# The inverse of the softmax totals and the scaling of the mix matrices, moved to GpSimd

## The edit

The reciprocal on VectorE and the two scalings on ScalarE are gone. GpSimd raises the two totals to the power -1 and scales the mix matrix twice, in its slot s between the mask of slot s + 2 and the row scaling of slot s + 3. It also releases `scores_free`, at its wait for the sums. `total` and `cut8` have four buffers instead of two (the other places of `cut8` and the semaphore `inv_ready` are left out of the diff). `normalise_mix` was called at the head of the background step "softmax" on ScalarE, before the exponentials of slot s + 1.

```diff
@@ -248,10 +248,11 @@
         k_rows = sb("k_rows", [P, N])
 
         top8 = sb("top8", [P, 2, 2, 8])
-        cut8 = sb("cut8", [P, 2, 2, 8])
+        cut8 = sb("cut8", [P, 4, 2, 8])
         neg_max = sb("neg_max", [P, 2, 2])
-        total = sb("total", [P, 2, 2])
+        total = sb("total", [P, 4, 2])
         inv_total = sb("inv_total", [P, 2, 2])
+        minus_one = sb("minus_one", [P, 2])
 
         halo = edge_hi[32:32 + 3 * C, 0:TT * D].rearrange("p (t d) -> p t d", t=TT)
         halo_w = edge_lo[32:32 + 3 * C]
@@ -567,6 +567,7 @@
                                          base=0, pattern=[[-1, P]], channel_multiplier=1))
                 pool.sem_inc(ident_ready, 1)
                 chain(pool.memset(power[:], -0.5))
+                chain(pool.memset(minus_one[:], -1.0))
                 for e in range(2):
                     chain(pool.memset(head_sel[DH * e:DH * e + DH, 2 + e:3 + e], 1.0))
 
@@ -630,6 +631,19 @@
                     pool.tensor_tensor(own, own, future[:], ALU.subtract if negated(order[s]) else ALU.add).then_inc(scores_ready, 1)
 
 
+            def divide_mix(s, order):
+                summed = [k for k in range(2) if plan(2 * order[s] + k)[0] != "all"]
+
+                pool.wait_ge(exp_ready, tally(exp_ready, 2))
+                if summed:
+
+                    pool.wait_ge(sum_step, tally(sum_step, len(summed)))
+                pool.sem_inc(scores_free, 1)
+                chain(pool.tensor_tensor(inv_total[:, s % 2, :], total[:, s % 4, :], minus_one[:], ALU.pow))
+                for k in range(2):
+                    pool.tensor_scalar(mix_n[:, s % 2, k, :], post_mix[:], inv_total[:, s % 2, k:k + 1], 1.0, ALU.mult, ALU.mult
+                                       ).then_inc(mix_ready, 1)
+
             def scale_rows(s, order):
                 r = s % 2
                 n = cols(2 * order[s] + 1)
@@ -657,6 +671,7 @@
                     return
                 if s + AHEAD < NP or not last:
                     mask_future(*later(s, AHEAD, order))
+                divide_mix(s, order)
                 if s + AHEAD + 1 < NP or not last:
                     scale_rows(*later(s, AHEAD + 1, order))
 
@@ -1188,14 +1203,7 @@
                     kind = plan(b)[0]
                     act.activation(probs[:, s % 2, k, 0:n], scores[:, s % 4, k, 0:n], ACT.Exp,
                                    bias=neg_max[:, s % 2, k:k + 1], scale=-1.0 if negated(order[s]) else 1.0,
-                                   accum_out=total[:, s % 2, k:k + 1] if kind == "all" else None).then_inc(exp_ready, 1)
-
-
-            def normalise_mix(s, order):
-
-                act.wait_ge(inv_ready, tally(inv_ready))
-                for k in range(2):
-                    act.mul(mix_n[:, s % 2, k, :], post_mix[:], inv_total[:, s % 2, k:k + 1]).then_inc(mix_ready, 1)
+                                   accum_out=total[:, s % 4, k:k + 1] if kind == "all" else None).then_inc(exp_ready, 1)
 
 
             def copy_probs(s, order):
@@ -1288,7 +1296,6 @@
                     act.wait_ge(x_used, tally(x_used))
                     act.dma_start(x_in[:], x[i + 1].rearrange("c (t p) d -> p c t d", p=P)).then_inc(x_here, 16)
                 if step == "softmax":
-                    normalise_mix(at["slot"], at["order"])
                     if at["more"]:
                         exponentials(*later(at["slot"], 1, at["order"]))
                 if step in ("dots1", "dots0") and (lo == 0 or i is None and step == "dots0"):
@@ -1519,18 +1526,10 @@
 
                     dve.wait_ge(block_step[k], tally(block_step[k]))
                     pr = probs[:, s % 2, k, 0:n]
-                    dve.scalar_tensor_tensor(out=pr, in0=scores[:, s % 4, k, 0:n], scalar=cut8[:, s % 2, k, at:at + 1], in1=pr,
+                    dve.scalar_tensor_tensor(out=pr, in0=scores[:, s % 4, k, 0:n], scalar=cut8[:, s % 4, k, at:at + 1], in1=pr,
                                              op0=ALU.is_ge if kind == "top" else ALU.is_le, op1=ALU.mult,
-                                             accum_out=total[:, s % 2, k:k + 1]).then_inc(sum_step, 1)
-
-
-            def give_inverse(s, order):
-                summed = [k for k in range(2) if plan(2 * order[s] + k)[0] != "all"]
-                if summed:
-
-                    dve.wait_ge(sum_step, tally(sum_step, len(summed)))
-                dve.reciprocal(inv_total[:, s % 2, :], total[:, s % 2, :]).then_inc(inv_ready, 1)
-                dve.sem_inc(scores_free, 1)
+                                             accum_out=total[:, s % 4, k:k + 1]).then_inc(sum_step, 1)
+
 
             def core(s, order, first, last):
                 new = (0, order) if s is None else later(s, 1, order)
@@ -1542,8 +1541,6 @@
                 if more:
                     give_max(*new)
                     start_cut(*new)
-                if s is not None:
-                    give_inverse(s, order)
                 if more:
                     find_cut(*new)
```

More of the change, by code:

```diff
@@ L351, in vit_layer @@
         exp_ready = sem("exp_ready")
-        inv_ready = sem("inv_ready")
         mix_ready = sem("mix_ready")
@@ L1487, in start_cut @@
                     if plans[k][0] == "low":
-                        dve.max(cut8[:, s % 2, k, :], src[k]).then_inc(block_step[k], 1)
+                        dve.max(cut8[:, s % 4, k, :], src[k]).then_inc(block_step[k], 1)
                     elif plans[k][0] == "top":
@@ L1499, in find_cut @@
                             dve.wait_ge(block_step[k], tally(block_step[k]))
-                            dve.match_replace(wrk[k], cut8[:, s % 2, k, :], src[k] if r == 1 else wrk[k], TAKEN
+                            dve.match_replace(wrk[k], cut8[:, s % 4, k, :], src[k] if r == 1 else wrk[k], TAKEN
                                               ).then_inc(block_step[k], 1)
@@ L1505, in find_cut @@
                             dve.wait_ge(block_step[k], tally(block_step[k]))
-                            dve.max(cut8[:, s % 2, k, :], wrk[k]).then_inc(block_step[k], 1)
+                            dve.max(cut8[:, s % 4, k, :], wrk[k]).then_inc(block_step[k], 1)
             def cut_and_sum(s, order):
```

## The computation

```python
edge = sqrt(square(conv(gray(x), scharr))).sum(1) / 2      # h, one 256x256 map per image
...
q, k = l2norm(q), l2norm(k)
dots = einsum('bhid,bhjd->bhij', q, k) * 10.0
dots = einsum('hg,bgij->bhij', W_pre_th, dots)             # mixes the heads
dots = where(causal, mask_value, dots)
vk = top_k(dots, 64)[0][..., -1:]
dots = where(dots < vk, mask_value, dots)
attn = softmax(dots)
attn = einsum('hg,bgij->bhij', W_post_th, attn)            # mixes the heads again
out = einsum('bhij,bhjd->bhid', attn, v) * head_scale
h = h + (out * sigmoid(x @ Wg + bg)) @ Wo
h = h + relu(layernorm(h) @ w1 + b1) @ w2 + b2
```

## The kernel as it stood

| | |
|---|---|
| time, median of 3 runs | 566.77 us (565.67 to 568.47) |
| the profiled execution | 566.59 us, span 564.9 us on its slowest core, 558.9 us on its fastest |
| TensorE matmul (PE) | 472.1 us busy, 84% |
| VectorE (DVE) | 446.2 us, 79% |
| ScalarE (ACT) | 292.6 us, 52% |
| GpSimd (POOL) | 181.7 us, 32% |
| granted TensorE clock | 0.889 of full speed on the slowest core |

### Profiler output for the unedited kernel

The page is one execution under the profiler, slowest core; times in us unless marked ns, Lnnn a source line. Parts: engine busy times, 40 slices in busy tenths (PEclk is TensorE's granted clock), DMA queues, the critical chain, the costliest instruction groups (busy, mean ns, idle before and its releaser), DMA issues. The chain is left out here.

```text
span 564.9 us, 9981 instructions; the slowest of 8 cores (558.9 to 564.9 us)
## 1 busy us (share of the span) xinstructions
PE 472.1 (84%) x2604; PEld 344.3 (61%) x2604; DVE 446.2 (79%) x2282; ACT 292.6 (52%) x947; POOL 181.7 (32%) x359
## 2 busy tenths in 40 slices
PE   8936867939978899899699999988799687778986
PEld 6725644618645446686468556756686456556865
DVE  3324136999996979899998699999988999899711
ACT  3322674527566336747675266576871465534301
POOL 6352324321554142325721323228411211421001
PEclk9976888978866599899989999999789799688998
DMA  6930023101001221111011311111111001200000
GB/s 204 279 124 13 9 55 65 25 12 24 12 1 23 36 64 22 23 29 22 11 20 23 94 20 22 26 22 21 18 26 37 15 15 29 40 13 0 20 10 10
DMA packets 26441, 21.70 MB, mean 38 GB/s; under 512 B 9540, under 2 KB 25092, under 8 KB 26384
## 3 DMA queue, kind: packets, MB, share of 16 engines
q1 hardware_dynamic: 22280, 15.69, 14.2%
q10 hardware_dynamic: 4104, 5.37, 2.9%
HBM read 10.83 MB, written 1.05 MB: 21 GB/s over the span
## 5 line engine op out<-in xcount | busy, mean ns | idle before, releaser
L1506 DVE MAX8 cut<-work 128x8 f32<-128x132 f32 (+20 forms) x588 | 171.7, 332 | 0.4
L1500 DVE MATCH_REPLACE8 work<-cut,work 128x244 f32<-128x244 f32 (+20 forms) x492 | 159.2, 331 | 0.0
L630 POOL TENSOR_TENSOR scores<-scores,future 128x8 f32<-128x8 f32 x128 | 24.7, 215 | 219.5 <-ACTq L1174 218.0
L806 PE MATMUL pt_ps<-mix_n,probs 128*128 128x128 f32 (+15 forms) x400 | 72.6, 308 | 24.3 <-ACT mix_n L1198 24.2
L806 PEld LDWEIGHTS pt_ps<-mix_n,probs 128*128 128x128 f32 (+15 forms) x400 | 48.8, 168 | 54.4 <-ACT mix_n L1198 36.5
L1198 ACT ACTIVATE mix_n<-post_mix,inv_total 128x128 f32<-128x128 f32 x128 | 44.4, 395 | 46.6 <-DVE inv_total L1532 38.0
L1212 ACT COPY pt<-pt_ps 128x128 f32<-128x128 f32 (+14 forms) x196 | 40.9, 264 | 47.5 <-PE pt_ps L806 44.4
L791 PE MATMUL score_ps<-by_row,pre_mix 128*128 128x232 f32 (+16 forms) x136 | 52.5, 478 | 11.0 <-POOL by_row L643 10.7
L643 POOL TENSOR_TENSOR by_row<-by_row,k_rows 128x448 f32<-128x448 f32 (+13 forms) x64 | 49.7, 776 | 29.6 <-DMA by_row<-dots 28.5
L894 PE MATMUL bank<-k_t,q_t 64*128 64x132 f32 (+1 forms) x256 | 46.2, 455 | 12.0 <-ACT wide L1373 5.7
L894 PEld LDWEIGHTS bank<-k_t,q_t 64*128 64x128 f32 x256 | 35.4, 245 | 21.4 <-ACT wide L1373 6.5
(11 more groups left out here) (188 smaller groups left out, 836.3 us busy)
## 6 DMA issues: line engine op xcount, KB each, us to landing
x_in<-in_x_dram ACTq DMA_DIRECT2D x3, 768.0 KB, 7.4
w_sb<-in_L_ffn_w_dram SPq DMA_DIRECT2D x2, 1024.0 KB, 16.5
by_row<-dots SPq DMA_DIRECT2D x8, 130.0 KB
wq_sb<-in_L_attn_Wq_dram ACTq DMA_DIRECT2D x1, 1024.0 KB, 11.0
wk_sb<-in_L_attn_Wk_dram ACTq DMA_DIRECT2D x1, 1024.0 KB, 13.4
wv_sb<-in_L_attn_Wv_dram SPq DMA_DIRECT2D x1, 1024.0 KB, 10.5
wo_sb<-in_L_attn_Wo_dram SPq DMA_DIRECT2D x1, 1024.0 KB, 16.9
wg_sb<-in_L_attn_Wg_dram SPq DMA_DIRECT2D x1, 1024.0 KB, 14.9
```

Of the source, the lines that this page charges most:

```text
L806: last_mm = pe.matmul(pt_ps[k][0:j1 - j0, P * t:P * t + P], probs[:, s % 2, k, j0:j1], mix_n[:, s % 2, k, :], start=True, stop=True)
L1500: dve.match_replace(wrk[k], cut8[:, s % 2, k, :], src[k] if r == 1 else wrk[k], TAKEN).then_inc(block_step[k], 1)
L1506: dve.max(cut8[:, s % 2, k, :], wrk[k]).then_inc(block_step[k], 1)
```

## Measured

Run time went up by 2.0%.

The changed kernel takes 577.12 us (median of 4 runs, 575.86 to 579.40); the kernel before took 566.94 us beside it. The ratio is 1.0197, with a 95% interval of 1.0129 to 1.0265. That core span is 561.9 us in the profiled execution before and 570.2 us after.

The account below looks back on a forecast made before the run. The prediction took VectorE and TensorE to bound the kernel together. From 566.8 us it took 16 us saved on VectorE and added 10 us of new waiting on TensorE, giving 561 us, range 553 to 574.

Parts of the forecast that it names:

- That VectorE and TensorE bound the kernel together: Where the change acts: VectorE busy 199.2 of 210 us (320 to 530 us), TensorE 209.6 of 230 (200 to 430 us).
- What is saved, 16 us: On VectorE: 64 reciprocals removed, 9.9 us, plus 6 us less waiting for exponentials, about 16 us less in all.
- the expected drop of VectorE's waits for exponentials: VectorE waited 12.1 us for exponentials (7.0 + 5.1); half of that was expected to go.
- The new waiting, 12 to 29 us: TensorE waited for the mix in 29 places; 0.4 to 1.0 us more in each gives 12 to 29 us.
- the slot taken as example: Slot at 352 us: TensorE began at 353.3; mask, power and scaling on GpSimd were to make it about 354.2.
- About half, 10 us, should reach the end: Of TensorE's new waiting, 10 us lengthens the kernel; VectorE's long cuts and the queue of two slots ahead absorb the rest.
- The way to the other side that was named: TensorE, 91% busy, carries late mixes and rows whole, 25 us against 16 saved: about 575 us; slower had chance 0.28.
- ScalarE's wait for the inverse: ScalarE's in-order wait, 38.0 us in 20 places, holding up the next exponentials and the emptying of banks; the change removes it.

## Review

### Why the prediction was wrong

The forecast was 561 us, from 16 us saved on VectorE and 10 us of new waiting on TensorE. The kernel took 577.1 us (ratio 1.0197, 1.0129 to 1.0265). The main cause is the handover of the scaled mix to TensorE: on GpSimd it runs behind the mask and then behind a power of 0.71 us. With the reciprocal put back on VectorE (0.15 us each) and only the scalings left on GpSimd, the median of the kernel's eight core spans was 558.9 to 560.9 us in three runs, against 570.2 for the changed kernel and 561.9 for the kernel before: all of the loss goes with the power, though VectorE gets 9.9 us of work back.

- **That VectorE and TensorE bound the kernel together** held only in part. VectorE was 95% busy from 320 to 530 us, but it works slot by slot at the end of a loop through TensorE, ScalarE and GpSimd. In medians of the cores its busy time fell from 446 to 439 us, its idle time rose from 115 to 131 us, and the time rose.
- **What is saved, 16 us (9.9 of reciprocals and 6 of VectorE's waits for exponentials).** It was of the right kind and, if anything, somewhat too large. With the same order on GpSimd but neither power nor scaling executed (the division is left out) the core span was 550.0 and 547.2 us, 12 and 15 us under the kernel before, ratio 0.9768 (0.9603 to 0.9932). That is the most that freeing VectorE and ScalarE could give, since this kernel also hands over sooner than the one before. In the changed kernel the expected drop of VectorE's waits for exponentials did not come: 12.7 us, after 12.1. With the reciprocal back on VectorE it did: 7.1 us.
- **The new waiting, 12 to 29 us (0.4 to 1.0 us in each of 29 places).** Its size and place were right. The 29 places are those of TensorE's weight loads, whose waits for the mix rose from 36.5 to 51.7 us; the matmuls' own rose from 24.2 to 37.9. In the slot taken as example the matmul was forecast to begin about 0.9 us later after the score copy; it began 2.07 us after the start of the copy, where it had been 1.02 us. VectorE's wait for the mask rose from 13.8 to 19.0 us.
- **The step that failed: "About half, 10 us, should reach the end", since VectorE's long cuts and the queue of two slots would absorb the rest.** The cost is about 20 us, twice the forecast: that much longer is the core span of the changed kernel than that of the one without power and scaling (570.2 and 550.0 us). In between, the three waits of this loop (TensorE for the mix, TensorE for the rows, VectorE for the mask) grow from 16.6 + 18.1 + 11.1 = 45.8 us to 37.9 + 9.7 + 19.0 = 66.6 us, 21 us more. With the row scaling put ahead of the mix they are 61.4 + 4.3 + 27.6 = 93.3 us, 27 us more again, and the span grows by another 17 us. These are waits of two engines that run side by side, so their sum is a yardstick and no account of the span; by it next to nothing of the first 21 us is absorbed and a third of the next 27.
- **Why so little is absorbed** can be read from the order in the kernel, though no run breaks this loop alone: the mix of a slot releases TensorE's products, TensorE makes the scores of a later slot only behind them, ScalarE copies these scores, GpSimd masks them, and the next mix now stands behind that mask, where on ScalarE it stood behind the copy alone. What lengthens the step from mask to mix comes back in each slot where GpSimd waits for the scores, and a queue of slots ahead does not shorten it.
- **The way to the other side that was named**, late mixes and late rows carried whole by TensorE, 25 us against 16 saved and 575 us, came nearest in the number and in the late mixes, but not in the rest. TensorE's waits for rows did not grow (10.7 and 9.7 us, though the row scaling began 1.5 us later in the example), and with the rows early and the mix later still the ratio was 1.0434 (1.0266 to 1.0602). Nor did TensorE carry it as idle time: that rose only from 91 to 93 us against the kernel before. The rest of its span is busy time, from 471 to 477 us for the same matmuls at a granted clock of 0.887 instead of 0.893. Whether the lower clock follows from longer pauses of TensorE was not tested; with the mix ahead of the mask the clock was 0.896 and the core span still 568.6 us.
- **The order on GpSimd** is no way out. With the mix ahead of the mask, TensorE's wait for it fell to 16.2 us, but the waits for rows and mask rose to 21.3 and 28.6 us, 66.1 in sum, and it took 571.7 us in its one comparable run.
- **ScalarE's wait for the inverse** was rightly seen as costly, but its worth is not measured by itself. With the power on GpSimd and the scalings back on ScalarE, the kernel took 600.9 and 602.4 us: ScalarE waited 88.7 us for inverses, where it had been 38.0 us before the change. With the scalings alone on GpSimd ScalarE is rid of that wait, and the kernel is about as fast as before.

Contention between VectorE and GpSimd isn't the cause. The operation that zeroes and sums the probabilities, with two inputs in SBUF, took 428 ns on average before and 404 ns after, though GpSimd works 90 us more. VectorE is busy 439 us with the power and the scalings on GpSimd and 437 us with neither executed, and GpSimd's own powers took 0.71 us both before (713 ns) and after (707 ns). In single cases it was longer: of the four on 204 columns before the change one took 0.65 us, with a row scaling on GpSimd that had begun 0.1 us before it, and the others 0.42 to 0.43, two of them with GpSimd at work beside them too. The Trainium skill, page "SBUF — State Buffer", section "SBUF: two separate sides", says that such an operation and a GpSimd operation that reads SBUF hold a shared port pair exclusively, and that the one that starts first blocks the other. The lengthened single cases fit that, and the averages show that this change did not bring more of them.

### What to carry to other kernels

An engine with idle time is free only for work that nobody waits for. Before work is moved to it, follow one handover in the timeline, from the event that starts it to the engine that waits, and add up what will stand between them in the new queue. Charge all of it where that engine goes on to feed the next handover of the same loop; absorption is to be shown, not assumed. Move the parts one by one: here the scalings could go to GpSimd at no cost that shows (562.8, 563.2 and 571.1 us, beside 566.9 to 574.6 for the kernel before), and the inverse belonged where it took 0.15 us.

### What was not expected of the hardware

- A power on GpSimd of 128x2 elements takes 707 ns, a reciprocal of the same size on VectorE 154 ns, 4.6 times less. Powers of 128x1, 128x8 and 128x16 in the kernel before took 565, 1676 and 2919 ns, so each further column costs about 0.16 us (from 8 to 16 columns: 1243 / 8 = 155 ns). The Trainium skill, page "GPSIMD Engine Reference", section "Performance versus the Vector engine", gives GpSimd 1.96 times the time of VectorE for an addition of two tensors of 2048 columns. The trace shows more than twice that factor here, for a power against a reciprocal and on far smaller operands.
- A scaling of 128x128 by a column takes 0.37 to 0.38 us on GpSimd on average and 0.395 us on ScalarE: for this operation the two engines are alike.
- Half a change can be worse than the whole: the power alone on GpSimd gave 601 to 602 us, both parts 577 us, the scalings alone 562.8, 563.2 and 571.1 us.
